# Two graph layers on eight cores: engine orders, evacuations and score precision rearranged

### Which function is being tuned?

```python
def reference(x, adj, Wq, bq, Wk, bk, Wv, bv, Wo, bo, W, b):   # x (32, 256, 256), adj (256, 256)
    h = relu(layernorm(x))                                     # layer 1: masked attention, 8 heads of 32
    q, k, v = (split_heads(h @ M.T + c) for M, c in ((Wq, bq), (Wk, bk), (Wv, bv)))
    scores = where(adj == 0, -inf, einsum('bhqd,bhkd->bhqk', q, k) / sqrt(32))
    out = merge_heads(einsum('bhqk,bhkd->bhqd', softmax(scores), v))
    x = x + out @ Wo.T + bo
    h = relu(layernorm(x))                                     # layer 2: sum over neighbours
    mi, mj = h @ W[:, :256].T, h @ W[:, 256:].T
    deg = adj.sum(axis=1)
    return x + deg[None, :, None] * (mi + b) + einsum('ij,bjo->bio', adj, mj)
```

### What does the change do?

Q and K are kept as one float32 each, evacuated once (by ScalarE or VectorE), and a score is one float32 matmul instead of three float32r ones. The two weights of the second layer lie side by side, so that one matmul makes 512 columns for a token tile. Inputs, weights, adjacency and the output lie in memory by partition, 2 KB in one piece; the first input is one transfer instead of two, and results are stored from X. The turned probabilities have two buffers, and 7 of 16 copies of them go from ScalarE to VectorE; two second normalisations and two spreadings of reciprocals go to GpSimd, one first normalisation goes back to VectorE. Every engine's list and every bank is set anew. The calls of `keep_busy` make 30 fillers, all ahead of the second graph's scores, where they made 19, five of them late. Semaphores are kept by graph.

```diff
-        Q = two("Q", [P, 2, FC, N], F32R)
-        K = two("K", [P, 2, FC, N], F32R)
+        Q = two("Q", [P, FC, N])
+        K = two("K", [P, FC, N])
-        PT = sb("PT", [P, PAIRS, 2, 2 * N])
+        PT = two("PT", [P, PAIRS, 2, 2 * N])
+        raw_ji = sb("raw_ji", [P, 2, FC, D])
+        split_ji = sb("split_ji", [P, 2, FC, 2, D], F32R)
...
+            load(X[0][:], x[0], x_loaded[0])
+            load(idn[:], ident, ident_loaded)
+            load_weight("k", K_W)
+            load_weight("q", Q_W)
+            load(bias_cols[:], biases, bias_loaded)
+            load(adj_i[:], adjacency[0], adj_loaded)
+            load(X[1][:], x[1], x_loaded[1])
+            load_weight("v", V_W)
...
+            def with_bias(n, c, bank, dst, bias, mm, ok):    # ScalarE; VectorE has the same with tensor_scalar
...
-                    done = act.activation(dst[:, HI, k], banks[:, bank, N * i:N * i + N], ACT.Identity, bias=bias[:, k:k + 1])
+                    done = act.activation(dst[:, k], banks[:, bank, N * i:N * i + N], ACT.Identity, bias=bias[:, k:k + 1])
...
-            weight_hi('k')
-            weight_hi('q')
-            input_hi(0, 0, bank=0)
-            input_hi(0, 1, bank=1)
-            weight_hi('v')
-            k_hi(0, 0, bank=0)
-            q_hi(0, 0, bank=1)
-            q_hi(0, 1, bank=2)
-            weight_hi('o')
-            k_hi(0, 1, bank=3)
+            weight_hi("k")
+            input_hi(0, 0, bank=5)
+            input_hi(0, 1, bank=4)
+            weight_hi("q")
+            copy_k(0, 0, bank=7)
+            copy_q(0, 0, bank=0)
+            copy_k(0, 1, bank=1)
+            weight_hi("v")
+            copy_q(0, 1, bank=1)
             exps(0, 0)
...
+            def copy_probs(n, u, pair):                      # VectorE
...
+                dve.tensor_copy(PT[n][:, u], banks[:, pair[0]:pair[1] + 1]).then_inc(pt_ok[n][u], 1)
...
             norm_1(0, 0)
             norm_1(0, 1)
+            input_lo(0, 0, bank=5)
+            input_lo(0, 1, bank=4)
+            weight_lo("q")
+            degrees()
             gather_1(1)
-            input_lo(0, 0, bank=0)
-            input_lo(0, 1, bank=1)
...
                 for t in range(TT):
-                    for m, (u, v) in enumerate(PASSES):
-                        for a in range(HC):
-                            rows_a = slice(HD * a, HD * a + HD)
-                            done = pe.matmul(by_tile(banks_of_heads[a], None)[:, t], Q[n][rows_a, u, c, tokens(t)],
-                                             K[n][rows_a, v, c], start=(m == 0), stop=(m == len(PASSES) - 1))
+                    for a in range(HC):
+                        rows_a = slice(HD * a, HD * a + HD)
+                        done = pe.matmul(by_tile(banks_of_heads[a], None)[:, t], Q[n][rows_a, c, tokens(t)],
+                                         K[n][rows_a, c], start=True, stop=True)
...
+            def second_layer(n, t=None, pair=(0, 1), freed=()):
...
+                for tile in tiles(t):
+                    products = [(k, u, v) for k in range(FC) for u, v in PASSES]
+                    for m, (k, u, v) in enumerate(products):
+                        done = pe.matmul(banks[:, pair[tile]], GT[n][:, u, k, tokens(tile)],
+                                         split_ji[:, v, k].rearrange("p w f -> p (w f)"),
+                                         start=(m == 0), stop=(m == len(products) - 1))
...
+            keep_busy(16, bank=0)
+            turn_input(0, 0, bank=5)
+            turn_input(0, 1, bank=4)
+            keep_busy(3, bank=7)
+            project_k(0, 0, bank=7)
+            project_q(0, 0, bank=0)
+            project_k(0, 1, bank=1)
+            scores(0, 0, (3, 6, 5, 4))
+            project_q(0, 1, bank=1, freed=((k_ok[0], 2),))
+            keep_busy(3, bank=1, freed=((q_ok[0], 2),))
+            turn_input(1, bank=1)
+            scores(0, 1, (2, 7, 0, 3))
+            project_v(0, bank=6, freed=((min_ok, 2),))
+            turn_probs(0, 0, (4, 5), freed=((min_ok, 4),))
+            keep_busy(8, bank=2, freed=((min_ok, 5),))
...
```

More of the change, by code:

```diff
@@ L21 @@
 PASSES = ((HI, HI), (HI, LO), (LO, HI))
+Q_W, K_W, V_W, O_W, J_W, I_W = range(6)
 def graph_layers(nc, x, weights, biases, bias_rows, adjacency, ident, out):
-    B, N, D = x.shape
-    TT = N // P
+    B, _, TT, D = x.shape
+    N = TT * P
     FC = D // P
@@ L50, in sem, with each, two @@
             return ctx.enter_context(nc.semaphore(name))
-        raw = {w: sb(f"raw_{w}", [P, FC, D]) for w in "qkvoij"}
-        split = {w: sb(f"split_{w}", [P, 2, FC, D], F32R) for w in "qkvoij"}
+        def each(name, shape, dt=F32):
+            return [sb(f"{name}_{n}", shape, dt) for n in range(B)]
+        def two(name, shape, dt=F32):
+            buffers = [sb(f"{name}_{i}", shape, dt) for i in range(2)]
+            return [buffers[n % 2] for n in range(B)]
+        raw = {w: sb(f"raw_{w}", [P, FC, D]) for w in "qkvo"}
+        split = {w: sb(f"split_{w}", [P, 2, FC, D], F32R) for w in "qkvo"}
+        raw_ji = sb("raw_ji", [P, 2, FC, D])
+        split_ji = sb("split_ji", [P, 2, FC, 2, D], F32R)
         bias_cols = sb("bias_cols", [P, 2 * FC])
@@ L66, in graph_layers @@
         zeros = sb("zeros", [P, P])
[L68 to L73, removed]
+        minus_half = sb("minus_half", [P, TT])
         X = each("X", [P, TT, D])
[L77 to L80, removed]
+        bn1, mv1, rs1, ve1 = each("bn1", [P, TT, 6]), each("mv1", [P, TT, 2]), each("rs1", [P, TT]), each("ve1", [P, TT])
+        bn2, mv2, rs2, ve2 = each("bn2", [P, TT, 6]), each("mv2", [P, TT, 2]), each("rs2", [P, TT]), each("ve2", [P, TT])
         XN = two("XN", [P, TT, D])
         HT = two("HT", [P, 2, FC, N], F32R)
-        Q = two("Q", [P, 2, FC, N], F32R)
-        K = two("K", [P, 2, FC, N], F32R)
+        Q = two("Q", [P, FC, N])
+        K = two("K", [P, FC, N])
         V = two("V", [P, TT, D])
@@ L108, in graph_layers @@
[L108 to L114, removed]
@@ new lines, in graph_layers @@
+        y_mm, xb_ok, x1_ok, bn2_ok, mv2_ok, ve2_ok, rs2_ok, gt_mm, ji_mm, x1b_ok, mib_ok, a_mm, out_ok = (
+            sem(n) for n in ("y_mm", "xb_ok", "x1_ok", "bn2_ok", "mv2_ok", "ve2_ok", "rs2_ok", "gt_mm", "ji_mm", "x1b_ok",
+                             "mib_ok", "a_mm", "out_ok"))
+        xn1_ok, hthi_ok, ht_ok, q_ok, k_ok, rdx_ok, r_ok, othi_ok, ot_ok, xn2_ok, gthi_ok, gt_ok, mjhi_ok, mj_ok = (
+            [sem(f"{n}_{i}") for i in range(B)]
+            for n in ("xn1_ok", "hthi_ok", "ht_ok", "q_ok", "k_ok", "rdx_ok", "r_ok", "othi_ok", "ot_ok", "xn2_ok",
+                      "gthi_ok", "gt_ok", "mjhi_ok", "mj_ok"))
@@ L126, in entered @@
+        pt_ok = [[sem(f"pt_ok_{i}_{u}") for u in range(PAIRS)] for i in range(B)]
         def entered(n, t=1):
@@ L149, in by_tile, with one_a_tile @@
             return banks[:, bank, :count * D].rearrange("p (t f) -> p t f", t=count)
+        def one_a_tile(pair, t):
+            if t is not None:
+                return banks[:, pair[t]:pair[t] + 1].rearrange("p t (w f) -> p t w f", w=2)
+            return banks[:, pair[0]:pair[1] + 1].rearrange("p t (w f) -> p t w f", w=2)
         def span(t):
@@ L168, in load @@
                 sp.dma_start(dst, src).then_inc(loaded, N_DMA)
[L170 to L188, removed]
+            def load_weight(w, i):
+                load(raw[w][:], weights[:, i], weight_loaded[w])
@@ new lines, in _ @@
+            load_weight("q", Q_W)
[3 more added lines that the diff above has]
+            load_weight("v", V_W)
+            load(rows[:], bias_rows.rearrange("(a s f) -> a s f", a=1, s=3).to_broadcast([P, 3, D]), rows_loaded)
+            load_weight("o", O_W)
+            load(X[2][:], x[2], x_loaded[2])
+            load(raw_ji[:], weights[:, J_W:I_W + 1], weight_loaded["ji"])
+            load(X[3][:], x[3], x_loaded[3])
@@ L199, in _ @@
+            load(adjT_i[:], adjacency[1], adjT_loaded)
+            for n in range(B - 1):
+                store(n)
+            store(B - 1, 0)
+            store(B - 1, 1)
             sp.wait_ge(stored, N_DMA * (B - 1 + TT))
@@ L218, in scale_2, with normed, norm_1, norm_2 @@
                 inverse_deviation(rs2[n], ve2[n], mv2[n], t, ve2_ok, left(n, last(t)), rs2_ok)
[L220 to L224, removed]
+            def normed(dst, src, mv, rs, t, ok):
                 stand_alone(pool, pool_passed)
[L226 to L229, removed]
+                for i in tiles(t):
+                    done = pool.tensor_scalar(dst[:, i], src[:, i], mv[:, i, 0:1], rs[:, i:i + 1], ALU.subtract, ALU.mult)
+                done.then_inc(ok, 1)
+            def norm_1(n, t=None):
+                pool.wait_ge(rs1_ok, entered(n, last(t)))
+                if n >= 2:
+                    pool.wait_ge(ht_mm, entered(n - 2))
+                normed(XN[n], X[n], mv1[n], rs1[n], t, xn1_ok[n])
+            def norm_2(n, t=None):
+                pool.wait_ge(rs2_ok, left(n, last(t)))
```

(167 more changed lines are left out.)

517 lines of the change are left out of this document (198 added, 319 removed).

### Where does the old version spend its time?

The page is one execution under the profiler, slowest core; times in us unless marked ns, Lnnn a source line. Parts: engine busy times, 40 slices in busy tenths (PEclk is TensorE's granted clock), DMA queues, the critical chain, the costliest instruction groups (busy, mean ns, idle before and its releaser), DMA issues.

```text
span 97.6 us, 2711 instructions; the slowest of 8 cores (94.6 to 97.6 us)
## 1 busy us (share of the span) xinstructions
PE 83.0 (85%) x982; PEld 71.3 (73%) x982; DVE 69.9 (72%) x247; ACT 68.5 (70%) x191; POOL 35.0 (36%) x45
## 2 busy tenths in 40 slices
PE   5945390789996999997999899996999999999980
PEld 5924380579985987786989669895668974999880
DVE  0241808999959468969789993699498767869571
ACT  5015017547999999969999999999969997421310
POOL 1069315889989400005223000505305180065000
PEclk9999998557999999999999999999999999999999
DMA  2889898200000000000000000000300000030303
GB/s 57 152 213 214 173 310 288 71 7 3 0 3 0 0 7 0 0 7 0 0 0 7 3 0 7 0 0 0 114 0 3 7 0 0 0 107 7 107 7 107
DMA packets 4830, 4.84 MB, mean 50 GB/s; under 512 B 464, under 2 KB 4688, under 8 KB 4816
## 3 DMA queue, kind: packets, MB, share of 16 engines
q1 hardware_dynamic: 4816, 4.66, 17.6%
HBM read 3.61 MB, written 1.05 MB: 48 GB/s over the span
## 4 chain that ended last, share of the span: by engine, by line
PE 54%; DVE 18%; DMA 10%; issue 8%; SPq 4%; ACT 3%; DVEq 0%; ACTq 0%
PE banks L769 20%; PE banks L761 11%; DMA raw_v<-in_weights 10%; PE banks L843 6%; PE banks L817 6%; DVE PR L542 5%; PE banks L832 5%; PE banks L777 4%; SPq L168 4%; PE banks L888 2%; DVE XN L480 2%; DVE bn L469 1%; DVE HT L498 1%; ACT MJ L350 1%; DVE GT L498 1%
## 5 line engine op out<-in xcount | busy, mean ns | idle before, releaser
L320 ACT ACTIVATE PR<-PR,MN 128x256 f32<-128x256 f32 x64 | 31.8, 509 | 1.6 <-DVE MN L542 1.6
L542 DVE CUSTOM_DVE_ANT_0 PR<-banks,mask 128x256 f32<-128x256 f32 x64 | 23.2, 417 | 2.2 <-PE banks L817 2.1
L329 ACT ACTIVATE PT<-banks 128x1024 f32<-128x1024 f32 x16 | 16.0, 1020 | 0.1
L320 ACT ACTIVATION_READ_ACCUMULATOR PR<-PR,MN 128x1 f32 x64 | 12.9, 201 | 0.0
L244 POOL TENSOR_TENSOR OT<-OF,OT 128x512 fp32r<-128x512 f32 x3 | 3.9, 1286 | 22.0 <-ACT OT L339 22.0
L761 PE MATMUL banks<-HT,split_k 128*128 128x256 f32 x48 | 8.0, 320 | 3.3 <-DVE HT L498 3.3
L832 PE MATMUL banks<-idn,PR 64*128 64x64 f32 x256 | 10.8, 228 | 0.0
L250 POOL TENSOR_TENSOR X<-X,deg_bias 128x512 f32<-128x512 f32 x4 | 5.1, 1284 | 15.3 <-DVE X L578 15.3
L777 PE MATMUL banks<-idn,XN 128*128 128x128 f32 x32 | 5.9, 300 | 5.5 <-DVE K L507 3.2
L832 PEld LDWEIGHTS banks<-idn,PR 64*128 64x128 f32 x256 | 9.1, 139 | 2.0 <-issue 0.6
L469 DVE BATCH_NORM_STATS2 bn<-X 128x6 f32<-128x256 f32 x16 | 6.1, 414 | 5.5 <-DMA X<-in_x 5.5
(11 more groups left out here) (67 smaller groups left out, 155.0 us busy)
## 6 DMA issues: line engine op xcount, KB each, us to landing
X<-in_x SPq DMA_DIRECT2D x3, 256.0 KB, 6.3
rows<-in_bias_rows SPq DMA_DIRECT2D x1, 384.0 KB, 10.2
X<-in_x SPq DMA_DIRECT2D x2, 128.0 KB, 3.0
raw_k<-in_weights SPq DMA_DIRECT2D x1, 256.0 KB, 4.7
raw_q<-in_weights SPq DMA_DIRECT2D x1, 256.0 KB, 5.0
adj_i<-in_adjacency SPq DMA_DIRECT2D x1, 256.0 KB, 7.5
raw_v<-in_weights SPq DMA_DIRECT2D x1, 256.0 KB, 9.7
raw_o<-in_weights SPq DMA_DIRECT2D x1, 256.0 KB, 9.0
```

The lines of the kernel that those rows point to most:

```text
L320: done = act.activation(PR[n][:, h, t], PR[n][:, h, t], ACT.Exp, scale=-1.0, bias=MN[n][:, h, t:t + 1], accum_out=DEN[n][:, h, t:t + 1])
L329: act.activation(PT[:, u], banks[:, bank:bank + 2], ACT.Copy).then_inc(pt_ok, 1)
L542: done = dve.tensor_tensor_reduce(out=PR[n][:, h, t], in0=by_tile(bank, None)[:, t], in1=mask[:, t], scale=-SCALE, scalar=3e38, op0=ALU.ad ...
```

### How fast was the old version?

| | before |
|---|---|
| median of 3 runs | 99.25 us (98.66 to 100.68) |
| the profiled execution's own time | 99.52 us |
| its span, on the slowest core (all cores: 94.6 to 97.6) | 97.6 us |
| TensorE matmul, busy | 83.0 us (85%), 982 instructions |
| VectorE, busy | 69.9 us (72%), 247 instructions |
| ScalarE, busy | 68.5 us (70%), 191 instructions |
| GpSimd, busy | 35.0 us (36%), 45 instructions |
| chain that ended last | TensorE 54%, VectorE 18%, DMA 10%, issue 8%, SyncE's queue 4%, ScalarE 3% |
| DMA | 4830 packets, 4.84 MB, 4688 of them under 2 KB |

### Faster or slower?

Faster: a run takes 3.1% less time than it did.

The kernel after takes 95.77 us (median of 4 runs, 95.3 to 97.1), the kernel before 98.95 us (4 runs in the same jobs). The ratio is 0.969, with a 95% interval of 0.959 to 0.979: faster by 3.1%. The profiled execution took 95.83 us, and its span is 94.0 us.

The account below looks back on a forecast made before the run. Bounds: ScalarE's 5.56 us early wait for value weights, a low clock with TensorE gaps, and three nearly full engines from 50 us. 99.25 less 8 us on TensorE is about 91, plus 0.5 gives 91.5 us (87.5 to 96).

Parts of the forecast that it names:

- near 14 us, 8 us earlier: At the start: the first exponential begins near 14 us instead of 22.12, 8 us earlier; not all reaches the end.
- 0.5 us for the last stage: Last stage: 0.5 us added to the forecast time because VectorE takes more of that stage.
- stays near 70 us: VectorE's load: 7 copies of probabilities taken over and 16 low parts of Q and K lost nearly cancel.
- TensorE's sum: Gain counted on TensorE, 8 us: about 4 early idle, some 3 low-clock work, 1 from the second layer's wider matmuls.
- The strongest way to the other side: Full stage: VectorE's copies hold TensorE's banks, f32 scores do not overlap, about 102 us; chance of slower 0.04.

### Why the direction was right and the size wrong

The prediction said 91.5 us, 7.75 us or 7.8% less than 99.25; the kernel took 95.77 us beside 98.95, a gain of 3.2 us or 3.1%. The time lies in the range that was given (87.5 to 96 us), at its edge; the gain is four tenths of the forecast.

**The main cause of the gain: the earlier start.** ScalarE no longer waits for the value weights ahead of the first K and Q, nor VectorE for the second input ahead of the first hidden tile, and the first exponential starts at 14.62 us instead of 22.12. With these two orders alone put back in the changed kernel, the first exponential moved to 18.79 us and nothing was left of the gain: the ratio to the kernel before was 0.9986 (0.9926 to 1.0046). The prediction's estimate of "near 14 us, 8 us earlier" was right, and so was its choice of the cause, as far as it goes: on the median core the start is 7.1 us earlier, of which the two orders make 3.1 and a single evacuation of Q and K, tried alone in the kernel before, 1.4. What makes the rest was not tried; the layout in memory, which the prediction does not count, may be part of it.

**The step that failed most: 0.5 us for the last stage.** The prediction said that not all of the early start reaches the end, but its sum took off no more than these 0.5 us, for VectorE behind the last exponential. From the last exponential to the end the kernel takes 24.1 us instead of 20.0, and so it is on every core (23.9 to 24.3, before 20.0 to 20.1). The new lists leave more of the second layer for this stage. Before, 56 of 96 of TensorE's products with the second layer's weights and 24 of 32 sums over neighbours stood there, 11.0 us; now 41 of 48 products, of double width, and all 32 sums, 14.9 us. TensorE has 20.61 us to do there instead of 16.94, VectorE 18.93 instead of 13.70. With the start put back, without the gap fillers, with the degree products moved, with half copies or one-pass scores the stage stayed at about 24 us; in the kernel before with f32 Q and K alone it stayed at 20.1. So neither the start, the copies nor the scores make it longer, and what is left of the change is the second layer: its new place in the lists and its wider matmuls. That its place is the cause is argued from these counts; no run changed it. It takes 4.1 us of the 7.5 that the start had won, the stretch of the exponentials gives 0.2, and 3.6 us of span remain.

**The second step that failed: VectorE's load "stays near 70 us".** It rose from 69.9 to 77.4 us. The forecast set 7 us of copies of turned probabilities, at ScalarE's 1.02 us each, against the 16 low parts of Q and K, 7.1 us. Three things were missed.
- VectorE takes 1.22 us for such a copy, so seven take 8.5 us.
- Other evacuations came with them. A Q and a K take 0.88 and 0.87 us, a copy of denominators 0.69, a high part of attended values 0.43, one of hidden values 0.69: 3.6 us.
- Short steps of VectorE between SBUF and SBUF take longer beside GpSimd. The two products of degree and bias rose from 0.6 to 2.7 us, and ten normalisations take 6.7 us (4.8 to 6.7 on the eight cores) where twelve took 5.5 (4.6 to 6.5).

VectorE is then busy for 51.10 of the 55.3 us between the first and the last exponential (before: 44.74 of 55.5), and ScalarE, which was the fullest with 53.22 us, loses 5.5 us of work while the stretch gets only 0.2 us shorter; TensorE has 51.47 us to do there instead of 52.59. Taking work off VectorE shortens the stretch: with the degree products moved behind the second graph's minima it was 53.9 us and the kernel about 1% faster than with the whole change; with VectorE's copies cut to half width it was 53.2 us and the kernel about 1.9% faster.

**The third step that failed: TensorE's sum.** From the 10th us on, the forecast took 4 us of idle time and 4 us of work away from it. Idle time fell by 3.2 us (from 10.99 to 7.77, the end included), the work only by 0.4 (76.61 to 76.23). The low clock did go: 1.00 instead of 0.82 and 0.84 from 10 to 30 us. It gave about 1.2 us in the projections of Q and K (14.26 us before; 12.79 after, and 0.23 ahead of the 10th us), not 3. The wider matmuls of the second layer gave 1.3 us (13.1 to 11.8). But f32 scores took 9.2 us where 8.5 were spent and 8.1 foretold, and fillers in that stretch took 3.0 us instead of 1.9. Without the 11 of them that stand in the gaps the kernel took 96.2 us, a ratio of 0.971 (0.959 to 0.983): no gain or loss by them is seen. Nor does the clock explain the gain: in the kernel before, one core had a clock of 1.00 from 10 to 30 us, and its span was 95.9 us beside 94.6 to 97.6 on the others.

**The strongest way to the other side**, copies that hold TensorE's banks and f32 scores without overlap, did not come in that strength: a block of scores takes 1.15 us instead of 0.98. The scores do count, though: with one float32r pass instead of f32, which leaves out the low parts of Q and K, TensorE had 5.1 us less to do, and the kernel was about 2.9% faster.

What stays open: whether another order of the second layer would have kept the last stage at 20 us. That was not tried.

### What carries over to other kernels?

A start that comes 7.5 us earlier is worth only what the engines behind it can take up: cut both traces at the first and the last step of the long middle stage, and compare the busy time of each engine in each part. When work moves from a full engine to one with room, count it at the receiving engine's rate, with everything else that moves along, and ask whether the receiver then sets the pace: here 6.4 us more on VectorE stood against 5.5 us less on ScalarE, and the stage stayed as long as it was. Then look at what is left for the end, when the middle stage is over: here the second layer, put off until then, made the last stage 4.1 us longer, more than half of what the start had won. And lists that wait on one another are moved together: the same start moved ahead in two engines' lists of the old kernel, with GpSimd's list left as it was, made it 7% slower.

### What did the runs show of the hardware?

VectorE's product of 128x256 in float32 from SBUF to SBUF took 344 ns with GpSimd idle and 1366 ns beside GpSimd's elementwise steps of 1.3 us, one after another: the product's 1.0 us more is most of one such step. The Trainium skill, page "SBUF — State Buffer", section "SBUF: two separate sides", says that VectorE in a two-port mode and GpSimd hold a shared pair of ports exclusively, each for a whole instruction; the trace agrees, 1366 ns beside 344, though no row shows in which mode the product ran.

Scores of a 32-row contraction in one f32 matmul were not cheaper than three float32r passes: 1.15 us for a block of 8 matmuls instead of 0.98 us for one of 24, at granted clock 1.00. One float32r pass of 8 took 0.51 us.

The granted clock fell behind idle time on TensorE, but not each time. It was 0.64 in a stretch of ten us behind one with 4.13 us of work. With the gap fillers left out, all eight cores had a gap of 2.03 to 2.41 us, and from 10 to 20 us six showed 0.83 to 0.88 and two 1.00. With the fillers in the gaps it was 1.00 there on all eight cores; with one-pass scores and the same fillers it was 1.00 on seven and 0.83 on one.
